# Attention scores as f32 products on 32-row tiles instead of stacked bf16 parts

**Trace summary.** One profiled execution on the slowest core, in us unless ns is written; L12 is line 12 of the kernel. 1 busy time (PEld: TensorE's weight loads), 2 busy tenths in 40 slices (PEclk: granted clock), 3 DMA queues, 4 the chain that ended last, 5 costly groups with the idle time before them and its releaser, 6 DMA issues. The chain is left out here.

```text
span 678.4 us, 14381 instructions
## 1 busy us (share of the span) xinstructions
PE 609.6 (90%) x4549; PEld 371.7 (55%) x4549; DVE 539.1 (79%) x1003; ACT 390.0 (57%) x738; POOL 442.4 (65%) x540
## 2 busy tenths in 40 slices
PE   5276889999999999999999999999998996888896
PEld 3153656565767666666657676666654543222243
DVE  2867487887888797979888887979877745899885
ACT  1541346554655556555556555565546554998693
POOL 6225377786878878787968788787876682666100
PEclk9759699999999999999999999999999999999999
DMA  7407253635536272635355362726154300000024
GB/s 229 133 22 196 75 114 112 140 115 83 165 78 164 57 185 70 147 115 102 129 95 164 79 167 51 186 70 147 66 123 133 58 1 0 2 0 1 0 95 155
DMA packets 95479, 68.23 MB, mean 101 GB/s; under 512 B 5073, under 2 KB 95185, under 8 KB 95441
## 3 DMA queue, kind: packets, MB, share of 16 engines
q1 hardware_dynamic: 95440, 67.75, 38.5%
HBM read 38.11 MB, written 29.36 MB: 99 GB/s over the span
## 5 line engine op out<-in xcount | busy, mean ns | idle before, releaser
L1560 DVE TENSOR_REDUCE nm<-rg 128x2 f32<-128x512 f32 x256 | 165.1, 684 | 22.5 <-PE rg L502 20.6
L1198 ACT ACTIVATE pr<-ex 128x512 f32<-128x512 f32 x256 | 138.5, 593 | 71.9 <-PE ex L502 69.2
L1974 POOL TENSOR_TENSOR pair<-pr 128x1024 f32<-128x1024 f32 x64 | 151.1, 2360 | 7.6 <-ACT pr L1198 7.4
L502 PE MATMUL rg<-kst,qst 96*128 96x256 bf16 x512 | 92.7, 279 | 10.2 <-DVE nm L1560 6.7
L502 PE MATMUL ex<-qst,kst 98*128 98x256 bf16 x512 | 78.7, 273 | 1.1 <-ACT pr L1198 0.6
L502 PE MATMUL osum<-pr,vs 128*32 128x256 f32 x1024 | 75.3, 388 | 1.6 <-DVE tt L1588 1.6
L502 PEld LDWEIGHTS rg<-kst,qst 96*128 96x128 bf16 x512 | 37.8, 98 | 64.8 <-DVE nm L1560 42.4
L502 PE MATMUL gen<-ewt,ekv 128*128 128x256 f32 x256 | 63.2, 392 | 0.1
L502 PEld LDWEIGHTS ex<-qst,kst 98*128 98x128 bf16 x512 | 44.9, 97 | 25.0 <-issue 11.1
L1600 DVE RECIPROCAL yw<-yw 128x256 f32<-128x256 f32 x32 | 56.1, 1753 | 1.1
L1999 POOL TENSOR_TENSOR spl<-rest,spl 128x512 bf16<-128x512 f32 x32 | 37.1, 1159 | 29.2 <-ACT spl L1261 28.7
(11 more groups left out here) (165 smaller groups left out, 1250.3 us busy)
## 6 DMA issues: line engine op xcount, KB each, us to landing
split_scratch<-spl SPq DMA_DIRECT2D x32, 384.0 KB, 2.9
qst<-split_scratch SPq DMA_DIRECT2D x32, 384.0 KB, 5.8
kst<-split_scratch SPq DMA_DIRECT2D x32, 384.0 KB, 7.2
split_scratch<-spl SPq DMA_DIRECT2D x32, 256.0 KB, 2.7
xts<-in_xt SPq DMA_DIRECT2D x16, 256.0 KB, 2.8
xns<-in_xn SPq DMA_DIRECT2D x16, 256.0 KB, 3.1
split_scratch<-spl SPq DMA_DIRECT2D x32, 128.0 KB, 2.0
out_h<-x2t SPq DMA_DIRECT2D x7, 512.0 KB, 2.9
```

The lines of the kernel that those rows point to most:

```text
L502: return nc.tensor.matmul(o, a, b, start=start, stop=stop)
L1198: nc.scalar.activation(pr[:, u % 4, 2 * half:2 * half + 2, :], ex[:, half, :], ACT.Exp, scale=float(FH) ** -0.5).then_inc(S["exp_done"], 1)
L1560: nc.vector.tensor_reduce(nm[:, b[1] % 2, j // 4 % 2, c:c + 2], rg[:, n % 2, :].rearrange("p (s k) -> p s k", s=2), AX.X, ALU.max, negate= ...
L1974: nc.gpsimd.tensor_tensor(ps2[:, m % 2], pr[:, 2 * m % 4], pr[:, 2 * m % 4 + 1], ALU.add).then_inc(S["pair_ready"], 1)
```

**Timings so far.**

- median of three runs: 678.94 us (675.82 to 678.99)
- profiled execution, its own time: 680.21 us
- its span: 678.4 us
- PE, PEld busy: 609.6, 371.7 us
- DVE busy: 539.1 us
- ACT busy: 390.0 us
- POOL busy: 442.4 us
- bytes moved by DMA: 68.23 MB

**Task.**

```python
qs = (x @ Wq.T).reshape(b, s, H, 2, F)        # H = 8, F = 16, s = 256
ks_ = (x @ Wk.T).reshape(b, s, H, 2, F)
vs = (x @ Wv.T).reshape(b, s, H, DH)          # DH = 32
scores = jnp.einsum('bqhif,bkhif->ibhqk', qs, ks_) * F ** (-0.5)
atts = jax.nn.softmax(scores, axis=-1)
att = atts[0] - diff_weight * atts[1]
o = jnp.einsum('bhqk,bkhe->bqhe', att, vs)
```

**Modification.** q and k stay in f32. For each side ScalarE makes two copies of the projected tile (`parts`), in which `own` keeps the 16 rows of one kind in each 32-row group and zeroes the other 16; `unit` puts a one in one of the zeroed rows of k, and the maximum goes into the same row of q (`max_row`). The columns of Wq and Wk are put in another order once, so that a 32-row group holds two heads of one map. A score product is then an f32 product on one 32-row tile. The parts, the DRAM scratch, the stacks and `split_max` go. The maxima are filled two banks at a time, with two products in alternating row tiles; `scores` waits for both exponentials before it fills both banks. The orders of all engines, and of the ring (`FILLS`), are new. In the feed-forward layer the transposes of the chunk before the last come between the two halves of the last down projection.

```diff
+def place(d, r):
+    return d % 2, 2 * (d // 2 % 2 == 0) + r
...
-            spl = sb("spl", [P, 2, 3, NG * L], BF16)
-            rest = sb("rest", [P, 2, NG * L])
-            qst = sb("qst", [P, 2, NG * SLOTS, L], BF16)
-            kst = sb("kst", [P, 2, NG * SLOTS, L], BF16)
+            own = sb("own", [P, 2])
+            unit = sb("unit", [P, 2])
+            qm = sb("qm", [P, 2, 2, NG, L])
+            km = sb("km", [P, 2, 2, NG, L])
...
-                    def write_parts(b):
...
-                    def load_stacks(b):
...
                     def max_row(b, g):
                         par = b[1] % 2
                         sp.wait_ge(S["row_copied"], at(b, 2, g + 1))
-                        sp.dma_start(qst[SROWS:KROWS, par, g:NG * SLOTS:NG, :], mrow[:, g, :]).then_inc(s_mrow[g][par], 16)
+                        for w in range(2):
+                            first = FH * (1 - w)
+                            sp.dma_start(qm[first:P:DH, par, w, g, :], mrow[w * HG:(w + 1) * HG, g, :]
+                                         ).then_inc(s_mrow[g][par], 16)
...
+                    def rows(r):
+                        return slice(r * DH, (r + 1) * DH)
+
+                    def wait_for_maxima(ring, b, d):
+                        for j in (2 * d, 2 * d + 1):
+                            free(ring, ring.plan[f"max {j}", b[1]][-1])
+                        if d == 0:
+                            pe.wait_ge(S["parts_ready"], at(b, 4, 4))
+
+                    def maximum(ring, b, d, w):
+                        par = b[1] % 2
+                        for r in range(2):
+                            n = ring.plan[f"max {2 * d + r}", b[1]][0]
+                            t, tile = place(d, r)
+                            last = mm(rg[:, n % 2, w * L:(w + 1) * L], qm[rows(tile), par, w, d // 4, t * P:(t + 1) * P],
+                                      km[rows(tile), par, w, d // 4, :])
+                            if w == 1:
+                                last.then_inc(S["ring_filled"], 1)
+
+                    def maxima(ring, b, d):
+                        wait_for_maxima(ring, b, d)
+                        for w in range(2):
+                            maximum(ring, b, d, w)
...
+                    def wait_for_scores(b, u):
...
+                        if b[0] is not None or 16 * b[1] + 2 * u > 0:
+                            pe.wait_ge(S["exp_done"], at(b, 16, 2 * u))
+
+                    def score(b, u, w):
+                        par = b[1] % 2
+                        g, i, kt = u // 4, u // 2 % 2, u % 2
                         for half in range(2):
-                            if b[0] is not None or 16 * b[1] + 2 * u + half - 1 > 0:
-                                pe.wait_ge(S["exp_done"], at(b, 16, 2 * u + half - 1))
-                            for j in range(2):
-                                m = slot(g, (2 * half + j) * 2 + i)
-                                last = mm(ex[:, half, j * L:(j + 1) * L],
-                                          kst[0:KROWS, par, m, kt * P:(kt + 1) * P],
-                                          qst[0:KROWS, par, m, :])
-                            last.then_inc(S["scores_done"], 1)
+                            tile = 2 * i + half
+                            last = mm(ex[:, half, w * L:(w + 1) * L], km[rows(tile), par, w, g, kt * P:(kt + 1) * P],
+                                      qm[rows(tile), par, w, g, :])
+                            if w == 1:
+                                last.then_inc(S["scores_done"], 1)
+
+                    def scores(b, u):
+                        wait_for_scores(b, u)
+                        for w in range(2):
+                            score(b, u, w)
+
+                    def scores_and_maxima(ring, b, u, c, d):
+                        wait_for_scores(b, u)
+                        wait_for_maxima(ring, c, d)
+                        for w in range(2):
+                            score(b, u, w)
+                            maximum(ring, c, d, w)
...
-                    def high_part(b, side, bank):
-                        nc.scalar.activation(spl[:, side, 0, :], gen[:, bank, :], ACT.Copy).then_inc(S["qk_high"], 1)
-                    def middle_part(b, side):
-                        nc.scalar.activation(spl[:, side, 1, :], rest[:, side, :], ACT.Copy).then_inc(S["qk_middle"], 1)
+                    def parts(b, side, bank):
+                        act.wait_ge(S["qk_done"], at(b, 2, side + 1))
+                        if side == 0 and some(back(b, 2)):
+                            act.wait_ge(S["scores_done"], at(back(b, 2), 16, 16))
+                        dst = (qm, km)[side][:, b[1] % 2].rearrange("p w g l -> p w (g l)")
+                        for w in range(2):
+                            bias = unit[:, w:w + 1] if side else 0.0
+                            nc.scalar.activation(dst[:, w, :], gen[:, bank, :], ACT.Identity, bias=bias,
+                                                 scale=own[:, w:w + 1]).then_inc(S["parts_ready"], 1)
...
-                    def rest_of(b, side, bank):
-                        nc.vector.tensor_tensor(rest[:, side, :], gen[:, bank, :], spl[:, side, 0, :], ALU.subtract
-                                                ).then_inc(S["qk_rest"], 1)
...
-                    def split_max(ring, b, g):
-                    def low_part(b, side):
...
                     def tick(t, ring):
+                        drain_max(ring, b2, 12)
                         drain_max(ring, b2, 13)
                         drain_max(ring, b2, 14)
                         drain_max(ring, b2, 15)
+                        drain_values(ring, b0)
+                        third_norm(b4)
                         combine(b3, 1)
                         mix(b0, 0, 1)
                         drain_max(ring, b1, 0)
                         drain_max(ring, b1, 1)
+                        mix(b0, 1, 0)
                         drain_max(ring, b1, 2)
                         drain_max(ring, b1, 3)
+                        first_norm(b0, 0)
                         drain_max(ring, b1, 4)
                         drain_max(ring, b1, 5)
+                        largest(b4)
                         drain_max(ring, b1, 6)
                         drain_max(ring, b1, 7)
+                        combine(b2, 0)
                         drain_max(ring, b1, 8)
                         drain_max(ring, b1, 9)
+                        second_norm(b0)
                         drain_max(ring, b1, 10)
                         drain_max(ring, b1, 11)
+                        add_attention(b3, 1)
```

More of the change, by code:

```diff
@@ L409, in _ @@
                     load_x(B[1])
-                    sp.dma_start(wqs[:], rows(wq)).then_inc(W["qkv"], 16)
-                    sp.dma_start(wks[:], rows(wk)).then_inc(W["qkv"], 16)
+                    for w, dst in ((wq, qm), (wk, km)):
+                        sp.dma_start(dst[:, 1, 0].rearrange("p k e -> p (k e)").rearrange("p (k e) -> p k e", e=E), rows(w)
+                                     ).then_inc(W["qk"], 16)
                     sp.dma_start(raw[2], rows(wd)).then_inc(s_wf[2], 16)
@@ L770, in head @@
-                        project_q(B[1], 1)
-                        queries(ring, B[2])
-                        pe.wait_ge(S["y_ready"], at(B[1], 2, 2))
-                        project_k(B[1], 0)
-                        pe.wait_ge(S["qk_rest"], at(B[1], 2, 1))
-                        mixed(B[2], 0, 1)
-                        scores(B[0], 0)
-                        maximum(ring, B[0], 12)
-                        pe.wait_ge(S["qk_rest"], at(B[1], 2, 2))
+                        maxima(ring, B[0], 0)
@@ new lines, in head @@
+                        project_out(B[1], 0)
+                        maxima(ring, B[0], 1)
+                        pe.wait_ge(S["h0_ready"], at(B[1], 1, 1))
+                        project_v(B[0], 0)
+                        maxima(ring, B[0], 2)
+                        maxima(ring, B[0], 3)
+                        turn_row(ring, B[0], 0)
+                        maxima(ring, B[0], 4)
+                        maxima(ring, B[0], 5)
+                        pe.wait_ge(S["y_ready"], at(B[1], 2, 1))
@@ new lines, in head @@
+                        turn_x1(B[1], 1)
+                        scores(B[0], 0)
+                        maxima(ring, B[0], 6)
+                        project_q(B[1], 1)
+                        keys_values(ring, B[2])
+                        pe.wait_ge(S["v_copied"], at(B[0], 1, 1))
+                        project_k(B[1], 0)
+                        maxima(ring, B[0], 7)
+                        scores(B[0], 1)
+                        pe.wait_ge(S["parts_ready"], at(B[1], 4, 2))
+                        mixed(B[2], 0, 1)
@@ L779, in head @@
+                        scores(B[0], 2)
+                        turn_row(ring, B[0], 1)
+                        attend(B[0], 0)
+                        queries(ring, B[2])
```

(332 more changed lines are left out.)

766 lines of the change are left out of this document (236 added, 530 removed), and 36 rows, old and new, of tables (FIRST_FILLS, LAST_FILLS).

**Effect.** Slower: a run takes 18.6% more time than it did.

| | changed kernel |
|---|---|
| median of three runs | 804.01 us (801.32 to 806.33) |
| ratio to the kernel before | 1.186, 95% interval 1.178 to 1.194 |
| span of the profiled execution | 801.9 us |
| PE, PEld busy | 726.6, 458.3 us |
| DVE busy | 520.0 us |

The same stretch as the earlier trace rows, in the changed kernel: its length, the busy times (counts) of PE, PEld, DVE, ACT and POOL, the granted clock, and DMA.

What follows compares the result with a forecast made beforehand. The tensor engine was taken to set the pace: 31.0 us a batch falling to 27.6, 3.4 us saved over some 15 batches, 51 us, plus about 6 us from start and end: 679 - 57 = 622 us, range 597 to 656.

Steps and rivals of the forecast that it cites:

- a full f32 product costs 38.9/160 = 243 ns: Score products on the tensor engine: price taken for one full f32 product; 32 pairs on two row tiles would take 7.8 us.
- The prices for column tiles and 64-row tiles: Tensor engine: 74 ns a product for four column tiles together, 72 ns for each 64-row product of 128 columns.
- The estimate of 6.7 us a batch for the score products: Tensor engine: 64 f32 products a batch, a mix between 7.8 us on two row tiles and 4.7 us on four.
- 10.4 us a batch: Tensor engine: cost of the replaced bf16 score products, from 104 us over ten batches.
- a saving of 3.7 us: Tensor engine: less work a batch once f32 score products replace the bf16 ones.
- The forecast way to slower: Score products: 32-row tiles do not overlap, 15.6 us a batch, 5.2 us more, kernel near 757 us; chance of slower 0.09.
- The tensor engine did bound the stage: Steady stretch: the tensor engine sets the pace, busy 428.46 of 440 us, with 30.2 of 31.0 us a batch.
- The vector engine's work: Vector engine: loses two subtractions of 686 ns a batch, 1.4 us, leaving about 24.4 us.
- The DRAM round trip: Start of the kernel: the round trip disappears, which shortens the start.
- start and end together: Start and end of the kernel: about 6 us saved beyond the batches.
- The feared coupling of the two banks: Maxima: a step needs both banks drained, so 684 ns reductions no longer overlap the next fill; other vector work stands between most.

**Why the prediction was wrong.**

**The main cause.** The changed kernel is slower because an f32 score product takes the tensor engine about four times as long as the bf16 product over 96 rows that it replaces (430 ns or more against 110 ns from start to start), and most of them (12 of 16 calls a batch) ran on only two of the four row tiles at a time, which wins back about half of that. The tensor engine sets the pace of the pipeline (it is idle for 0.8 of 38.4 us a batch), and its score work went from 8.2 to 13.9 us a batch. With the same orders and waits but the products in bf16, the kernel took 690.9 us instead of 804.0; with the products left in f32 and only the map of maxima to row tiles changed, so that more neighbours lie on four different tiles, 768.3 us. Four tiles throughout would at best have come out even: eight products on four tiles took 1.08 us, so 64 of them would take 8.6 us a batch by estimate, no less than the 8.2 us before.

**The step that failed.** The prediction took "a full f32 product costs 38.9/160 = 243 ns" from a group of the trace. The 160 are matmul records, and the trace has two for each f32 product: four products of 256 columns appear as x8 and take 1.72 to 1.93 us from their start to the next, 430 to 482 ns each. The count could have told it: the kernel makes eight such products a batch, and the row has 160 for ten batches. The prices for column tiles and 64-row tiles were halved in the same way. The estimate of 6.7 us a batch for the score products becomes 13.4 us when each is charged twice; 13.9 us were measured. The bf16 products, which are one record each, were also overcharged, at 10.4 us a batch: busy times of groups contain the overlap with their neighbours, and from start to start they took 8.2 us. Both errors leaned to the same side: a saving of 3.7 us was forecast, a loss of 5.7 us was measured.

**The forecast way to slower came near by two errors that cancel.** It was that 32-row tiles do not overlap, at 64 x 243 ns = 15.6 us a batch and 757 us. They do overlap. Four products on two tiles took 0.97 us, eight on four tiles 1.08 us, where 430 ns each one after the other would be 1.72 and 3.44 us. A product costs nearly twice the 243 ns, and two run side by side, so that 13.9 us came near 15.6 by chance; the time of the kernel was still 47 us above that forecast. The Trainium skill, in "TensorE: Matmul & The Clock Gate", section "Why this matters for your kernels", says that a product with 32 rows takes as long as one with 128 and that the gain is in tiles running together. The trace agrees, as the two products of each tile took 0.97 us and two full ones take 0.86 to 0.96 us.

**How the loss adds up.** A batch went from 31.1 to 38.4 us: 5.7 us are score products, 0.9 us the other tensor work (22.7 to 23.6 us from start to start), 0.6 us idle time. From the first reduction of maxima to the last the profile has 479.2 us before and 601.3 after, 122 of the 123.5 us by which the span grew; sixteen batches at 7.2 us would be 115, and the last two batches alone lost 20. The 0.9 us were not isolated; with the products in bf16 the other tensor work is no smaller (24.1 us), so the f32 rate of the score products is not what makes it grow. The Trainium skill, in "TensorEngine Tiling (Array Packing)", section "Key Properties", says that a change of tiling mode drains the engine. A full-array projection ahead of score products took 1.83 us here and 1.72 us before, which fits, but no run took the changes of mode away.

**What was right.** The tensor engine did bound the stage, and does after the change. The vector engine's work fell about as forecast, 26.6 to 25.4 us busy a batch, and was worth nothing, as it was not the limit: it now waits 52.8 us in 310 for the maxima. The DRAM round trip did vanish (68.23 to 17.93 MB), and the first reduction comes 5.5 us earlier (57.5 against 63.0 us), but from the last reduction to the first quantisation of the feed-forward layer it takes 38.2 us instead of 30.6, so that start and end together gained nothing. The feared coupling of the two banks cost almost nothing: with each bank filled on its own, and the products of one tile in a row, the kernel took 806.4 us, and the tensor engine idled 0.65 us a batch instead of 0.8.

**What to carry to other kernels.**

Before a price per product is taken from a trace, divide the count of the row by the products that the program makes, and take the price from the distance between starts in the timeline rather than from a group's busy time. Where row tiles are to pay, what counts is how many different tiles neighbouring products occupy: choose the map so that all four are in use, and compare the price of that with the bf16 products first (here 1.08 us for eight against 0.44 us for four). Work taken off engines that wait (here the vector engine, GpSimd and DMA) buys nothing if it is paid for on the engine that sets the pace.

**What the runs showed of the hardware.**

Products on different row tiles overlapped in each order that a run gave them in the program: with two calls one behind the other the trace has their matmuls in alternation, 20 ns apart, and merging the calls by hand changed nothing (768.45 against 768.27 us). The Trainium skill, in "TensorE: Matmul & The Clock Gate", section "Part 3: Packing small matmuls — row/col tiling", says that matmuls start and end strictly in program order. In this trace the records of tiles 2 and 3 start among those of tiles 0 and 1, which the program puts first; as ends are modelled, only the starts can be set against it, and there the measurement decides.

Four f32 products over all 128 rows cost 1.72 to 1.93 us and four on two row tiles 0.97 us, four bf16 products on two row tiles 0.23 to 0.31 us, and four bf16 products over 96 rows without tiles 0.44 us.
